# One mixture-of-experts kernel on one core: the first layer's expert weights copied by a DMA queue, no longer by ScalarE

**Profiler page.** How to read it: one execution, slowest core, us unless ns; L and a number is a source line. 1 busy time by engine, 2 the same in 40 slices (tenths; PEclk the granted TensorE clock), 3 DMA queues, 4 the chain that set the end, 5 groups by cost and what they waited for, 6 DMA issues and landing times. The chain is left out here.

```text
span 391.4 us, 8818 instructions
## 1 busy us (share of the span) xinstructions
PE 330.5 (84%) x2386; PEld 297.4 (76%) x2386; DVE 259.6 (66%) x941; ACT 202.6 (52%) x479; POOL 187.8 (48%) x217
## 2 busy tenths in 40 slices
PE   7997999999960788999999999696679999999800
PEld 7887999999950763677777777596669999999700
DVE  4883666654433999496878769899966656544326
ACT  3653666677732135539565561146326666667420
POOL 4017766776552022663727444020057777774611
PEclk9987999999995785899999999797599999999955
DMA  6694555555425000000000000002035555554363
GB/s 168 199 335 149 168 180 185 184 188 184 171 102 215 1 2 0 0 0 2 1 2 0 3 0 3 0 2 79 30 111 163 188 183 183 179 189 164 124 225 107
DMA packets 29907, 42.73 MB, mean 109 GB/s; under 512 B 5363, under 2 KB 14757, under 8 KB 29861
## 3 DMA queue, kind: packets, MB, share of 16 engines
q1 hardware_dynamic: 23748, 29.58, 22.0%
q0 software_dynamic: 4096, 8.40, 7.4%
q10 hardware_dynamic: 2016, 4.20, 2.8%
HBM read 14.33 MB, written 7.34 MB: 55 GB/s over the span
## 5 line engine op out<-in xcount | busy, mean ns | idle before, releaser
L452 POOL DMA_INDIRECT XG<-xn_rows,rows_in x64 | 60.8, 949 | 71.0 <-DVE rows_in L1246 49.9
L656 PE MATMUL PS<-XT_all,W1B 128*128 x624 | 85.0, 280 | 3.3 <-DVE XT_all L1276 2.1
L668 PE MATMUL PS<-H,W2B 128*128 128x128 f32 x624 | 82.6, 276 | 0.4 <-DMA W2B<-W2S 0.4
L656 PEld LDWEIGHTS PS<-XT_all,W1B 128*128 128x128 f32 x624 | 77.0, 194 | 4.5 <-issue 4.3
L668 PEld LDWEIGHTS PS<-H,W2B 128*128 128x128 f32 x624 | 75.8, 192 | 0.9 <-DMA W2B<-W2S 0.6
L460 POOL DMA_INDIRECT y_rows<-YS,rows_out x64 | 61.4, 959 | 30.9 <-issue 15.9
L960 ACT ACTIVATE H<-PS,W1B 128x128 f32<-128x128 f32 x156 | 48.8, 364 | 44.3 <-PE PS L656 44.1
L1297 DVE TENSOR_SCALAR YT_all<-PS,W2B 128x128 f32 x78 | 27.4, 351 | 64.5 <-PE PS L668 63.0
L950 ACT ACTIVATE W1B<-W1S 128x516 f32 x78 | 49.4, 633 | 22.0 <-DMA W2S<-in_L_ffn_W 8.2
L539 PE MATMUL PS<-ones 128*128 128x128 f32 x256 | 43.3, 348 | 16.8 <-DVEq L1594 15.8
L539 PEld LDWEIGHTS PS<-ones 128*128 128x128 f32 x256 | 41.8, 260 | 17.0 <-DVEq L1594 16.0
(11 more groups left out here) (196 smaller groups left out, 510.0 us busy)
## 6 DMA issues: line engine op xcount, KB each, us to landing
W2B<-W2S SPq DMA_DIRECT2D x78, 256.5 KB
W1S<-in_L_ffn_W SPq DMA_DIRECT2D x1, 2048.0 KB, 10.4
W2S<-in_L_ffn_W SPq DMA_DIRECT2D x8, 256.0 KB, 7.8
xn_rows<-XN ACTq DMA_DIRECT2D x8, 256.0 KB, 4.3
YT_all<-y_rows SPq DMA_DIRECT2D x4, 512.0 KB, 6.1
YT_all<-y_rows ACTq DMA_DIRECT2D x4, 512.0 KB, 6.3
X<-in_L_attn_x SPq DMA_DIRECT2D x4, 256.0 KB, 4.8
XG<-xn_rows,rows_in POOLq DMA_INDIRECT x64, 2.9
```

The source lines that it names most:

```text
L452: g.indirect_dma_start(out=XG[:, u, :], out_offset=None, in_=xn_dram, in_offset=bass.IndirectOffsetOnAxis(ap=rows_in[:, i:i + 1], axis=0)) ...
L656: last = mm(PS[2 + 2 * half + j % 2][:, c * P:(c + 1) * P], W1B[w][:, h * P:(h + 1) * P], XT_all[:, ds(start, P)], start=True, stop=True)
L668: last = mm(PS[1 + 6 * (j % 2)][:, 0:P], W2B[w][:, c * D:(c + 1) * D], H[w][:, c, :], start=(c == 0), stop=(c == HC - 1))
```

**Timings so far.**

- time, median of 3 (lowest to highest): 394.75 us (391.11 to 395.44)
- the profiled execution: its time, its span: 393.13 us, 391.4 us
- PE busy: 330.5 us (84%)
- DVE busy: 259.6 us (66%)
- ACT busy: 202.6 us (52%)
- ACT copy of W1 (L950): 78 of 633 ns, 49.4 us
- DMA queue of SP and ACT (q1): 29.58 MB, 22.0% of the 16 engines' span

**Reference program.**

```python
def _moe(x, Wr, br, W1, b1, W2, b2):          # 2048 tokens, D = 128, E = 8 experts, H = 512
    xt = x.reshape(-1, D)
    logits = xt @ Wr + br
    top_vals, top_idx = jax.lax.top_k(logits, 2)
    ...
    gate = jax.nn.softmax(sparse_logits, axis=-1)
    h = jax.nn.relu(jnp.einsum('td,edh->teh', xt, W1) + b1)
    y = jnp.einsum('teh,ehd->ted', h, W2) + b2
    out = jnp.einsum('ted,te->td', y, gate)

x = x + 0.5 * _moe(_layernorm(x), ...)
x = x + mamba_block(_layernorm(x), ...)
x = x + 0.5 * _moe(_layernorm(x), ...)        # the same expert weights again
```

**Change tried.** SP's loop over the steps gets a second DMA, ahead of that of W2: it copies W1S of the step's expert into W1B, after waits for the three semaphores that ACT waited for. The copies on ACT go. In place of one semaphore that counts all copies there is one for each buffer, raised by 16 by each DMA, and the three waits for W1B are changed to it.

```diff
-        s_w1 = sem("s_w1")
+        s_w1 = [sem(f"s_w1_{u}") for u in range(TRIO)]
...
# SP
                     w = j % TRIO
                     e = sp_.value_load(te_i[0:1, j:j + 1], min_val=0, max_val=NE - 1)
                     if layer * SLOT_TILES + j >= TRIO:
+                        sp_.wait_ge(s_upb, layer * SLOT_TILES + j - TRIO + 1)
+                        sp_.wait_ge(s_ra, layer * SLOT_TILES + j - TRIO + 1)
+                        sp_.wait_ge(s_rb, layer * SLOT_TILES + j - TRIO + 1)
+                    sp_.dma_start(W1B[w][:], W1S[:, ds(e, 1), :].rearrange("p a h -> p (a h)")).then_inc(s_w1[w], 16)
+                    if layer * SLOT_TILES + j >= TRIO:
                         sp_.wait_ge(s_ytw, layer * SLOT_TILES + j - TRIO + 1)
                     sp_.dma_start(W2B[w][:], W2S[:, ds(e, 1), :].rearrange("p a d -> p (a d)")).then_inc(s_w2[w], 16)
...
# PE, up(j); the ReLUs of ACT and DVE change alike
-                    pe.wait_ge(s_w1, B0 + j + 1)
+                    pe.wait_ge(s_w1[w], 16 * (layer * SLOT_TILES // TRIO + j // TRIO + 1))
...
# ACT
-                def weights_of(j):
-                    w = j % TRIO
-                    e = act.value_load(te_i[0:1, j:j + 1], min_val=0, max_val=NE - 1)
-                    if B0 + j >= TRIO:
-
-                        act.wait_ge(s_upb, B0 + j - TRIO + 1)
-                        act.wait_ge(s_ra, B0 + j - TRIO + 1)
-                        act.wait_ge(s_rb, B0 + j - TRIO + 1)
-                    A(W1B[w][:], W1S[:, ds(e, 1), :].rearrange("p a h -> p (a h)"), ACT.Copy).then_inc(s_w1, 1)
...
-                for j in range(TRIO):
-                    weights_of(j)
                 for step in range(-1, SLOT_TILES):
                     if step + 1 < SLOT_TILES:
                         relu(step + 1)
-                    if TRIO <= step + 3 < SLOT_TILES:
-                        weights_of(step + 3)
```

More of the change, by code:

```diff
@@ L954, in relu @@
                     act.wait_ge(s_upb, B0 + j + 1)
-                    act.wait_ge(s_w1, B0 + j + 1)
+                    act.wait_ge(s_w1[w], 16 * (layer * SLOT_TILES // TRIO + j // TRIO + 1))
                     if B0 + j >= TRIO:
@@ L1281, in relu @@
                     dve.wait_ge(s_upa, B0 + j + 1)
-                    dve.wait_ge(s_w1, B0 + j + 1)
+                    dve.wait_ge(s_w1[w], 16 * (layer * SLOT_TILES // TRIO + j // TRIO + 1))
                     if B0 + j >= TRIO:
```

**Forecast.** PE sets the end until W1 comes late through SP's in-order queue: 0.45 us late over three steps is 0.15 us a step, 11 us over some 72 steps, plus about 1 us at the first up: 407 us, range 396 to 423.

**Effect.** Slower: a run takes 12.1% more time than it did.

The changed kernel takes 443.47 us (438.39 to 445.05, 10 runs) against 394.94 us before (391.11 to 397.25, 10 runs). The ratio is 1.121, with an interval of 1.115 to 1.127: 48.5 us slower, where 407 us had been forecast. The times are medians of all executions; the ratios leave out executions in a slower state, one of these ten and, further down, one of the four with the spare buffers. The profiled execution has a span of 440.2 us.

A forecast was written before the change was run, and what follows sets the result against it.

The forecast's parts named there:

- No gain from the relief of ACT: Expert stages: PE is busy throughout, so taking 0.63 us a step off ACT gains nothing.
- The chain: SP's queue, expert stages: W1 for step k+4 issues behind W2, which waits for step k's bias; 3.25 us available.
- The sum of the chain: Bias to up(k+4): 0.14, 1.21 and about 2.05 us make 3.40; 0.3 more for semaphore and gathers' packets.
- From W2's issue to W1's: SP in the expert stages: 1.21 us between issues where nothing is waited for, register load and address included.
- W1's flight: W1's DMA after its issue: about 2.05 us, read from W2's burst issued at 99.04 and ending about 101.1.
- the three steps of the loop: Expert stages: once PE waits, the loop closes over three steps, so 0.45 us of delay lengthens each by 0.15 us.
- The first up product: First layer's first up: needs W1 by DMA instead of in 0.63 us, adding about 1 us.
- The rival: SP's register load, most of 0.7 us, perhaps runs during the bias wait; kernel stays at 395 us; within 1%: 0.18.

The follow-up runs named there:

- the spare buffers: Kernel before, ACT copies included, with SP's second DMA added where the change has it, but into three buffers no engine reads: 420.65 us, ratio 1.060.

**Why the prediction was right in its direction and wrong in its size.**

**The main cause.** W1's copy comes too late for PE: PE stands idle before the up products for 34.2 us, for 3.3 before. It comes too late because SP issues two register-addressed copies a step in one order, with the W1 copy of the next step behind W2 and W2's wait for the second bias. Of the 48.5 us, putting the W1 copy of the next step ahead of the W2 copy gives back 25.5 (418.0 us), loading the expert's number once a layer in place of once a step 15.8 (427.6 us), both together 37.1 (406.4 us), all with the same bytes. Fewer bytes help on the same path: with W1's copy cut to a quarter the kernel took 425.6 us in the order of the change, and 401.6 us with W1 ahead. The 11.4 us that order and load leave are near what the bytes cost by themselves: one DMA a step with the bytes of both, in the kernel before, takes 402.3 us, 7.4 more.

**No gain from the relief of ACT: right.** In the kernel before PE was busy for 10.00 of 10.00 us in the middle of the stage. ACT's busy time fell from 202.6 to 153.3 us, and nothing became faster by it. This is read from the busy times; no run took the copies off ACT without a DMA in their place.

**The chain (bias of step k, issue of W2, issue of W1, up of step k+4): right.** PE idles in front of the up product for 34.2 us, for 3.3 before. With W1 ahead of W2 the chain is gone, and about half of the loss with it.

**The sum of the chain, 3.40 us plus 0.3 for meeting other packets: the step that failed; two of its terms were too small.**
- From W2's issue to W1's, 1.21 us had been taken from two issues at the start of a stage, before any copy of weights moved. In the changed kernel the 38 gaps of the first stage have a median of 1.53 us. What grew is the register load between the two: its median is 0.27 us in the kernel before and 0.52 us in the changed one. Without it W1 follows after 0.59 us.
- W1's flight had been read as 2.05 us, plus 0.3 as an estimate, from a single copy of W2. In the first stage PE was seen waiting for W1 in 15 steps after the fourth; from issue to up they took 2.52 to 4.81 us, with a median of 2.95 and a mean of 3.37. In the median of these 15 the last packet landed 2.44 us after the issue, and up started 0.54 us after that. More traffic hardly slowed the bulk of a copy: 120 of W1's 128 packets had landed 2.02 us after the issue (median of the stage), of W2's in the kernel before 1.97 us. The two things missing are the 0.5 us from landing to use, and the copies whose last packets come late.

The copy that the 2.05 us were read from was such a late one. It was issued at 99.04 us in the kernel before, and its last eight packets landed one after another until 102.59, 3.55 us after the issue. They are nearly all that moves in this stretch (DMA share and GB/s last):

```profile
101.50:102.50 1.00, 1.00 (x12) 1.00 (x11) 0.17 (x2) 0.91 (x3) 0.70 (x1) 1.00 0.08 23
```

The reading took the end of the large burst for the end of the copy. That it came near the median landing of W2 there (2.11 us) is luck.

With the medians the chain from the bias (0.14 us to W2's issue, then these two terms) is 0.14 + 1.53 + 2.95 = 4.62 us for the 3.25 that the kernel before left between that bias and the up product, 1.37 too late; spread over the three steps of the loop, 0.46 us a step, and not 0.15; over some 72 steps, 33 us. (The first up product, for which about 1 us had been added, starts 2.0 us later.) Measured, the first stage lost 25.4 us over 38 steps, 0.67 a step. The part between lies in six steps in which W1's copy met an instruction fetch on a DMA engine (last part of this document): these six last 3.72 us in the mean and make 10.2 of the 25.4 us. The other 32 last 2.48 us for 2.01 before, 0.47 more, as the medians have it.

**What had not been looked at: SP's own time for a pair of copies, W1 and W2.** The forecast took the chain for the only limit. With the W1 copy of the next step issued ahead of W2, SP issues without a pause and needs a median of 2.27 us a pair, for a step of 2.01 us: 418 us is a limit of SP, not of the chain. The same pace, with the copies going to buffers that nobody reads, made it 420.7 us.

**The rival (SP loads the register while it waits anyway, so nothing is lost): refuted** by the 15.8 us that the loads alone give back.

**What stays open.** Splitting W2's copy into two halves, at the bytes of before, costs 7 us; twice the bytes in one issue cost 7 us; two whole copies a step, one of them to buffers that nobody reads, cost some 25. The register load goes with it (medians of 0.37, 0.27 and 0.55 us), but why it takes longer between two whole copies was not shown. In the two runs with one load a layer all steps read the weights of the same expert, which could also change the traffic a little.

**What to carry to other kernels.**

Taking work off an engine that has time to spare gains nothing, and the queue that takes it over has an order and a pace of its own: add up everything that it does in a step (issues, register loads, waits in its order), under the load that it will have, and compare that with the step. Put a copy ahead of a wait that it doesn't need. Take a flight's time up to the start of its consumer, over many copies and by the late ones: the consumer waits for the last part of a copy, which the end of a burst doesn't show.

**What the runs showed of the hardware.**

**One late DMA engine holds up a whole copy.** The first stage of the changed kernel has six instruction fetches on queue q8, of 16 KB (0.34 MB / 21 over the whole kernel), one each in 48 to 50, 62 to 64, 74 to 76, 92 to 94, 104 to 106 and 120 to 122 us. The steps in which they fall (up at 48.78, 61.45, 74.41, 92.46, 104.10 and 120.57) are 3.29, 3.57, 4.03, 2.85, 4.28 and 4.28 us long; the other 32 have a median of 2.49. The fetch in 104 to 106 us (DMA queues: packets, MB, share of 16 engines), two stretches after it (the last two columns are the DMA share and GB/s), and the up product that waits:

```profile
q8 instruction: 1, 0.02, 4.7%
```

```profile
105.90:106.40 0.50, 0.46 (x5) 0.27 (x3) 0.00 (x0) 0.29 (x2) 0.00 (x0) 1.00 0.94 365
...
106.90:107.40 0.50, 0.00 (x0) 0.00 (x0) 0.00 (x0) 0.00 (x0) 0.50 (x1) 1.00 0.06 12
```

```profile
103.88 0.49 SPq L393 DMA_DIRECT2D W1B<-W1S  x1
...
108.38 0.82 PE L661 MATMUL PS<-XT_all,W1B 128*128 x5 [2.02 <-issue]
```

The fetch takes 4.7% of 16 engines in 2 us, that is 1.5 us if one engine does it. Afterwards the DMA share is 0.06, a sixteenth: one engine is at work and fifteen have nothing to do, while up waits for a W1 issued 4.5 us earlier. The single packets of the trace show it directly: the fetch runs from 105.14 to 106.63, 120 of the 128 packets of W1 have landed by 105.86, and the last eight follow one after another from 106.63, the end of the fetch, to 107.74. Up starts 0.64 us later. In the second stage six more fetches meet a W1 copy, and all six copies land late, 2.6 to 4.1 us after their issue, for a median of 2.25 us; five other copies of that stage land after more than 2.6 us too. The Trainium skill, page "DMA: Bandwidth & Descriptors", section "Why a DMA increments its semaphore by 16 and not by 1", says that a DMA runs on up to 16 engines which finish independently, and that only the full count means that all data have landed; the trace agrees (0.06 of DMA share during the wait). That the fetch is what made this engine late is read from this order of the packets and from the twelve coincidences; no run took the fetches away. The kernel before has as many fetches (21), but its up products do not wait for a DMA.

**An issue's row tells nothing of the flight.** SP's row is 0.49 us long for nearly every copy, whether up could start 2.5 or 4.8 us after it. The Trainium skill, page "Perfetto Trace Analysis", section "DMA Instruction — HWDGE (DVE, Sync)", says that the profiled time ends with the sequencer's part and does not hold the movement of the data; the trace agrees, with these numbers.

**A short wait of PE can hide in its busy time.** With one DMA of twice the width a step (W1's bytes added to W2's, ACT's copies kept; 402.3 us) PE is busy for 9.95 of 10 us and waits for nothing by name, but has 84 matmul records in 94 to 104 us where the kernel before had 91. No records are missing for it, as both traces have 2386 in all. Matmuls in a row start 0.11 us apart while each record is 0.27 us long, so a wait of less than 0.16 us leaves no gap. From start to start of its matmuls, this run loses 8.5 us in the two stages, and 5.3 of them lie ahead of the first matmul of an up or down product. Which wait it is was not found.
